# One kernel's opening reordered: two accumulations of down sums, three single hidden tiles, and eleven unread matmuls at the start

### What does this kernel compute?

```python
# x: 32 samples of 64 channels x 512; cond weights: 200 samples of 64 x 64
w = weights[conditions]                      # one 64x64 matrix for each sample
xt = einsum('bct,bcd->bdt', x, w)            # hidden, 2048 tokens x 512
Wg, Wu = dequant_nvfp4(gate), dequant_nvfp4(up)   # 4096 x 512, a scale per 32 columns
Wd = dequant_nvfp4(down)                     # 512 x 4096
gelu = tanh-gelu(einsum('th,nh->tn', xt, Wg))
inter = gelu * einsum('th,nh->tn', xt, Wu)
out = x + einsum('tn,hn->th', inter, Wd)
```

### What was edited?

VectorE adds the down sums 5 and 6 of the first unit one step earlier each: sum 5 ahead of a transpose and the unpacking of the next down weights, sum 6 ahead of a difference of hidden operands. Three single hidden tiles of the second half stand between the first products in place of two, so one tile fewer stands ahead of the first product, and the last one comes after the third product. The small matmul `spread` moves into the middle of a tile, and the second turn and spread move one product later. On ScalarE the first piece of the down weights is converted earlier, and two rescalings of the first half come later; on VectorE one weight scaling moves behind two maxima. At the start VectorE fills a part of `w_down` with ones, and TensorE multiplies it eleven times into a bank that nobody reads.

```diff
-FIRST_ORDER = ((GATE, C11), "tile 0", (GATE, C21), "tile 1", (UP, C11), "turn", (UP, C21), "spread", (GATE, C12),
-               (GATE, C22), (UP, C12), (UP, C22))
+FIRST_ORDER = ((GATE, C11), "tile 5", (GATE, C21), "tile 6", (UP, C11), "tile 7", (UP, C21), "turn", (GATE, C12),
+               "spread", (GATE, C22), (UP, C12), (UP, C22))
...
# ScalarE
             gelu(0, C11)
+            down_hi(0, 0)
             keep_half(1, 3, 0)
             keep_half(1, 3, 1)
-            rescale(0, B11)
-            down_hi(0, 0)
             down_hi(0, 1)
             gelu(0, C21)
             inter_hi(0, C11)
-            rescale(0, B21)
+            rescale(0, B11)
             inter_hi(0, C21)
             act.wait_ge(h_factor_done, 2)
             hidden_hi(1, B11)
             hidden_hi(1, B21)
+            rescale(0, B21)
...
# VectorE
+            nc.vector.memset(w_down[:, 0, 0, :, :], 1.0).then_inc(ones_there, 1)
             dve.wait_ge(who_first_loaded, 16)
...
             largest_h(0, 2)
-            scale(0, GATE, 1)
             largest_h(0, 3)
             most_h(0)
+            scale(0, GATE, 1)
             turn(0, GATE, 1)
...
             inter_lo(1, C21)
+            add_down(0, 5)
             turn(1, UP, 1)
             shift(1, DOWN, 0)
             shift(1, DOWN, 1)
             mask(1, DOWN)
             scale_units(1, DOWN)
-            add_down(0, 5)
+            add_down(0, 6)
             difference_of(1, T1)
-            add_down(0, 6)
             inter(1, C12)
...
# TensorE
                 for kc in range(KC):
+                    if j == 1 and n == 1 and i == 0 and kc == 3:
+                        spread(h_largest[:, 0:1], 1, h_largest_done, 1, h_top_done)
                     for b in range(2):
...
+            pe.wait_ge(ones_there, 1)
+            for _ in range(11):
+                nc.tensor.matmul(bank[:, 6, :], w_down[:, 0, 0, 0, 0:P], w_down[:, 0, 0, 1, :], start=True, stop=True)
             pe.wait_ge(identity_made, 2)
...
             second_tile(1, 0)
-            spread(h_largest[:, 0:1], 1, h_largest_done, 1, h_top_done)
             second_tile(1, 1)
             second_tile(2, 0)
-            second_tile(2, 1)
...
                     pe.wait_ge(h_power_done, 1)
-                    second_tile(3, int(what[-1]))
+                    second_tile(int(what[-1]) // 2, int(what[-1]) % 2)
```

More of the change, by code:

```diff
@@ L193, in build @@
         behind_made = sem("behind_made")
+        ones_there = sem("ones_there")
         identity_made = sem("identity_made")
```

### Where does the old version spend its time?

One profiled execution on the slowest core, in us unless ns is written; L12 is line 12 of the kernel. 1 busy time (PEld: TensorE's weight loads), 2 busy tenths in 40 slices (PEclk: granted clock), 3 DMA queues, 4 the chain that ended last, 5 costly groups with the idle time before them and its releaser, 6 DMA issues.

```text
span 967.4 us, 12594 instructions
## 1 busy us (share of the span) xinstructions
PE 955.2 (99%) x4516; PEld 445.6 (46%) x4516; DVE 738.0 (76%) x948; ACT 379.8 (39%) x546; POOL 420.3 (43%) x369
## 2 busy tenths in 40 slices
PE   7998999999999999999999999999999999999998
PEld 7743444444444444444444444444444444444443
DVE  4978787777868778686877768687776868778546
ACT  2583453343434333333443333443333343433321
POOL 5568583442616344261534527144351724536000
PEclk9999999999999999999999999999999999999999
DMA  8401101110100111011011101101110010100013
GB/s 223 77 12 21 15 13 17 19 12 12 24 12 13 13 23 13 12 19 16 13 12 22 15 13 16 21 13 12 18 19 12 13 24 13 12 1 0 1 44 131
DMA packets 143360, 23.92 MB, mean 25 GB/s; under 512 B 138626, under 2 KB 138626, under 8 KB 143298
## 3 DMA queue, kind: packets, MB, share of 16 engines
q1 hardware_dynamic: 142290, 22.60, 13.4%
q0 software_dynamic: 384, 0.39, 0.2%
q10 hardware_dynamic: 624, 0.12, 0.1%
HBM read 18.89 MB, written 4.19 MB: 24 GB/s over the span
## 4 chain that ended last, share of the span: by engine, by line
PE 94%; ACT 2%; DVE 2%; issue 1%; DMA 0%; SPq 0%; DVEq 0%
PE bank L1078 30%; PE bank L1080 30%; PE bank L1079 30%; PE bank L1062 3%; DVE shifted L733 0%; ACT hidden L520 0%; ACT split L584 0%; DVE acc L873 0%; ACT hidden L525 0%; DMA split<-L_cond_weights 0%; ACT hidden L513 0%; DVE h_full L837 0%; DVE h_full L833 0%; ACT w_down L556 0%; DMA who_first<-itok_B 0%
## 5 line engine op out<-in xcount | busy, mean ns | idle before, releaser
L1078 PE MATMUL bank<-hidden,w_hi 128*128 128x512 f16 x888 | 337.6, 380 | 0.0
L1079 PE MATMUL bank<-hidden,w_hi 128*128 128x512 f16 x888 | 337.6, 380 | 0.0
L1080 PE MATMUL bank<-hidden,w_lo 128*128 128x512 f16 x888 | 337.6, 380 | 0.0
L873 DVE SCALAR_TENSOR_TENSOR acc<-bank,down_unit,acc 128x512 f32<-128x512 f32 x256 | 189.6, 741 | 83.7 <-PE bank L1080 82.4
L1078 PE MATMUL bank<-w_down,split 128*128 128x512 f16 x512 | 194.5, 380 | 2.8 <-DVE acc L873 2.8
L1080 PE MATMUL bank<-w_down,split 128*128 128x512 f16 x512 | 194.6, 380 | 0.0
L1079 PE MATMUL bank<-w_down,split 128*128 128x512 f16 x512 | 194.5, 380 | 0.0
L575 ACT ACTIVATE part<-part,gate_unit 128x512 f32<-128x512 f32 x90 | 64.8, 720 | 243.8 <-DVE part L850 243.8
L1078 PEld LDWEIGHTS bank<-hidden,w_hi 128*128 128x128 f16 x888 | 86.9, 98 | 111.1 <-ACT part L563 9.4
L850 DVE TENSOR_TENSOR part<-bank,part 128x1024 f32<-128x1024 f32 x90 | 109.2, 1213 | 34.9 <-PE bank L1080 33.4
L1080 PEld LDWEIGHTS bank<-hidden,w_lo 128*128 128x128 f16 x888 | 87.0, 98 | 105.3 <-issue 0.8
(11 more groups left out here) (95 smaller groups left out, 815.6 us busy)
## 6 DMA issues: line engine op xcount, KB each, us to landing
acc<-x SPq DMA_DIRECT2D x8, 512.0 KB, 5.7
packed<-L_ffn_gate_W_packed SPq DMA_DIRECT2D x64, 64.0 KB
packed<-L_ffn_up_W_packed SPq DMA_DIRECT2D x64, 64.0 KB, 2.0
packed<-L_ffn_down_W_packed SPq DMA_DIRECT2D x64, 64.0 KB, 2.3
out<-acc SPq DMA_DIRECT2D x16, 256.0 KB, 2.0
scales<-L_ffn_gate_scales SPq DMA_DIRECT2D x64, 4.0 KB
scales<-L_ffn_up_scales SPq DMA_DIRECT2D x64, 4.0 KB, 2.0
scales<-L_ffn_down_scales SPq DMA_DIRECT2D x64, 4.0 KB, 2.2
```

Of the source, the lines that this page charges most:

```text
L873: nc.vector.scalar_tensor_tensor(tile, down_bank(k), down_unit[:, u % 2:u % 2 + 1], tile, ALU.mult, ALU.add).then_inc(acc_done, 1)
L1078: nc.tensor.matmul(ps, a_hi, b_hi, start=(opens and n == 0), stop=False, skip_group_check=True)
L1079: nc.tensor.matmul(ps, a_hi, b_lo, start=False, stop=False, skip_group_check=True)
L1080: made = nc.tensor.matmul(ps, a_lo, b_hi_for_lo, start=False, stop=(n == len(terms) - 1), skip_group_check=True)
```

### How fast was the old version?

| | before |
|---|---|
| time, median of 3 runs | 970.69 us (969.88 to 970.74) |
| the profiled execution's own time | 969.21 us |
| its span | 967.4 us |
| TensorE (PE) busy | 955.2 us, 99% |
| VectorE (DVE) busy | 738.0 us, 76% |
| ScalarE (ACT) busy | 379.8 us, 39% |
| GpSimd (POOL) busy | 420.3 us, 43% |
| PE, waits that the profile shows | 6.1 us for the first sample weights, 2.8 us for an `acc` addition |
| granted TensorE clock, 85 to 110 us | 0.93 |
| granted TensorE clock, 110 to 960 us | 1.00 |

### What happened to the run time?

The kernel needs nearly the same time, 0.4% more.

The changed kernel takes 973.76 us (median; 973.72 to 974.72), the kernel before, timed beside it, 969.83 us (969.10 to 970.74): a ratio of 1.004, 95% interval 1.0029 to 1.005. It is slower by about 3.9 us.

What follows compares the result with a forecast made beforehand. TensorE was taken to set the end, with at most 6.5 us to win back, against an up product 1.3 to 3.3 us later and perhaps a 1.75 us slow stretch: forecast 973.0 us, range 967 to 977.

Steps and rivals of the forecast that it cites:

- The stop goes, but TensorE then meets the chain of the other engines: TensorE's 2.84 us wait for down sum 5 goes; the next up product then meets an interim result with 1.4 us slack.
- The transpose comes 0.74 us later, behind sum 5: On VectorE, the transpose at 88.64, on which the interim result hangs, comes 0.74 us later because sum 5 precedes it.
- It hangs on the last hidden tile: The chain starts at the last hidden tile, awaited by ScalarE until 46.78; a third product of 2.6 us now precedes it.
- The first product begins 0.75 us earlier: In the opening, TensorE's first product can't begin before VectorE's two operands at 34.6, 0.75 us earlier than before.
- If the ones keep the clock high (I doubt it): If the ones hold the clock up through the small tiles, another 1.9 us returns; last tile 2 us later, otherwise 4.
- The moved rescalings only balance: The rescalings moved in the change were expected only to balance, with no net gain or loss.
- The up product starts 1.3 to 3.3 us later: TensorE's up product, at 104.13 before the change, was expected to start 1.3 to 3.3 us later.
- A stop before it may again cost a slow stretch: A TensorE stop ahead of the up product may again bring slow matmuls costing 1.75 us.

### Why was the prediction right?

The forecast was slower by some 2 us, 973.0 us in a range from 967 to 977 (from the 970.69 us first timed for the kernel before); measured were 973.76 us against 969.83 for the kernel before, a ratio of 1.004 (1.0029 to 1.005). The direction and the mechanism held; two sizes, and one link of the mechanism, did not.

**The main cause.** The new order of hidden tiles and first products lets the last hidden tile of the second half of the tokens, and the scale that is found from it, come later, and the operands of the next unit's up product hang on that scale in one chain. With the old order put back, and the rest of the change left in, the kernel took 970.36 us, 3.4 us less; with the new order alone in the kernel before it took 974.14 us, 4.2 us more. Of this, the two small matmuls that turn and spread the largest value, one product later in TensorE's list, make about 1.5 us (971.87 against 970.36 us with only these two moved), and the places of the tiles the other 1.9 us (973.76 against 971.87). The tile of 2.1 us that no longer stands ahead of the first product saved only 0.4 us there: the product began at 36.00 after 1.15 us of waiting for VectorE's operands, against 36.40 without a wait where the old order was put back; and the tile now stands ahead of the scale. The single runs with only the two matmuls moved lie between 970.3 and 973.9 us, partly by the granted clock, so this division is rough.

**"The stop goes, but TensorE then meets the chain of the other engines."** Right. The stop of 2.84 us ahead of down sum 7 disappeared, and 13 us further on a stop of 3.06 us stood ahead of the up product. With the two additions moved in the kernel before and nothing else, the same happened, and the kernel took 970.62 us, 0.65 more than before, not the 4.6 us less that the stop and its slow matmuls seemed to promise. Removing a wait gave nothing, since the slack behind it was only 1.4 us, and the addition put ahead delayed the transpose, on which GpSimd's work hangs, by 0.7 us.

**"The transpose comes 0.74 us later, behind sum 5."** Right: 0.67 us from the start of the sum to that of the transpose.

**"It hangs on the last hidden tile."** Half right. The tile did come later, and 52.74 us against 46.78 was more than the 2 to 4 us of the forecast. As a measure it served, for in the changed kernel spread follows at the same distance as before and is 5.95 us late too (58.42 against 52.47). But with that tile alone moved ahead again, ScalarE took it up 2.7 us earlier and the kernel took 975.70 us, no less. What the chain waits for is the scale, and that needs the tile and also turn and spread, which wait for their place in TensorE's list behind whole products. With the tile and these two ahead together the kernel took 972.19 us, 3.5 less than with the tile alone ahead, of which 1.8 to 2.8 are left when runs of the same mean granted clock are compared. The prediction took the releaser of ScalarE's longest wait for the whole link; further on in ScalarE's list stands the scaling, whose factor goes from the tile through VectorE and, in turn and spread, twice through TensorE's list.

**"The first product begins 0.75 us earlier."** Wrong in the changed kernel, and the term of the sum that was mis-sized: it began 0.64 us later (36.00 against 35.36). VectorE's operands for it were 1.26 us later themselves (33.41 against 32.15 for their start), because the small tiles were late: the ones held TensorE until the first tile could start at 6.81 in place of 6.13, and the fourth waited 0.39 us for gathered sample weights. Three more of its matmuls ran at half rate, too. That makes 5.96 us of delay at the last tile out of the forecast 4 without a raised clock. This miss is not the cause of the loss: with the new order alone in the kernel before, the first product did begin 0.94 us earlier (34.42), and the time was 974.14 us all the same.

**"If the ones keep the clock high (I doubt it)."** The doubt was right. In the changed kernel the granted clock fell while the small tiles ran, and rose only after the first product; its stretches (length, then busy us and instructions of PE, PEld, DVE, ACT, POOL, then granted clock, DMA share, GB/s):

```profile
7.00:10.80 3.80, 3.80 (x34) 3.80 (x36) 0.69 (x1) 1.11 (x1) 2.88 (x4) 0.99 0.90 320
10.80:36.00 25.20, 23.66 (x185) 21.98 (x185) 19.85 (x38) 10.61 (x19) 10.58 (x11) 0.50 0.81 188
36.00:41.20 5.20, 5.20 (x12) 1.57 (x12) 5.13 (x6) 2.60 (x3) 2.03 (x2) 0.50 0.38 58
```

The ones ended at 6.87 us, 29 us ahead of the first product, and 25 us of that ran at the lower level (1.2 GHz) with TensorE busy nearly throughout. The ones alone, put into the kernel before, took it from 970.15 to 970.31 us; without them the changed kernel took 974.41. The Trainium skill, "TensorE: Matmul & The Clock Gate", section "The HAM clock gate (the 'warmup' mystery)", says that the low clock is the default and that activity releases it; the trace agrees for the wide products (the granted clock rose right behind the first of them), while over the 25 us of 64x64 matmuls it stayed at 0.50.

**"The moved rescalings only balance."** Right: from the last tile to the scaling of the second half it was 6.48 us in place of 7.53, and one rescaling of 1.04 us now stands directly behind.

**"The up product starts 1.3 to 3.3 us later."** 4.15 us (108.28 against 104.13). The interim result for it ended 5.51 us later: 4.91 at the scaling, 1.05 for the rescaling behind it, 0.67 for the sum ahead of the transpose, less 1.1 us on VectorE, where one subtraction took 1.28 us in place of 2.41. Before, it had begun 0.26 us after a GpSimd instruction of 2.12 us; now it began 1.4 us into it, and both ended 0.55 us behind it. The Trainium skill, "SBUF — State Buffer", section "SBUF: two separate sides", says that VectorE and GpSimd share one pair of ports as an exclusive lock, which whichever starts first holds for its whole instruction; the trace agrees with that. Of the 5.51 us the slack took 1.4.

**"A stop before it may again cost a slow stretch."** In the profiled execution it did not: the matmuls behind the 3.06 us stop ran 0.22 us apart. In two of the six runs it may have come (974.53 and 974.72 us at a mean granted clock of 0.982, the others 973.72 to 973.78 at 0.984). So that the forecast's time came within a microsecond is partly luck: its delay was too small, and the slow stretch that it allowed for did not come.

### What carries over to other kernels?

When a wait is removed, look for the next thing that the waiting engine needs, and how long ahead of its need it was ready: here a stop of 2.84 us with its slow matmuls was worth nothing, because the next input was ready only 1.4 us ahead. Work taken from ahead of a product whose operands are not there yet saves little: here 0.4 us of a tile's 2.1. A small matmul in the list of a busy engine costs little by its length (0.3 us here), but its place decides when a whole chain on the other engines starts, so move the work that the chain needs ahead of wide products, together with all its steps. And a warm-up has to reach the work that it is to speed up.

### What did the runs show of the hardware?

- The granted clock fell while 64x64 float32 matmuls ran back to back, and these gain next to nothing by the higher level: in the changed kernel's timeline of TensorE a tile of 16 takes 2.13 us at a granted clock of 0.50 and 2.08 us at 1.00, where a wide matmul halves its time (0.43 to 0.22 us from start to start):

```profile
15.65 2.13 PE L1066 MATMUL bank<-split,acc 64*128 64x64 f32 x16
...
45.92 2.08 PE L1066 MATMUL bank<-split,acc 64*128 64x64 f32 x16
```

- At the start of a trace the record of the granted clock can read 1.00 at either rate: before, it shows 1.00 while the first product's matmuls start 0.43 us apart, the rate of the lower level, and in the changed kernel while the eleven matmuls of ones take 4.87 us, again 0.43 us each. The distance between starts is the safer reading.
- A stop of 3.06 to 3.07 us was followed by slow matmuls (0.43 us apart, 1.75 us lost in such a stretch before) in the profiles without the ones, with the sums ahead alone, with the last tile ahead, and with tile and scale ahead, and by none in the changed kernel, with the old tile order put back, and with only turn and spread one product later. The Trainium skill, "TensorE: Matmul & The Clock Gate", section "HAM oscillation — how this bites in real kernels", says that a wait between bursts of matmuls can put the clock back; the runs agree, and show that stops of one length go either way.
- The arrival of gathered sample weights moves from one profiled execution to another: the fourth small tile waited 0 to 1.02 us for them in kernels whose matmuls up to there are the same but for the ones, and all marks behind it move along. A single profile of one kernel and one of the other can differ by that much without a cause in the change.
